# One more product with C on GpSimd, and the softplus chain one state later, in a selective-scan kernel

## Chip, cores and metric

The kernel runs on one core of a Trainium2 chip. The metric is the device time of one execution in microseconds (us), the median of several. Engines are called as the profile calls them: PE (TensorE matmul), PEld (its weight load), DVE (VectorE), ACT (ScalarE), POOL (GpSimd), SP (the queue of SyncE, which issues the DMAs).

## What is computed

A state-space block (Mamba in both directions, over two token orders), twice, then attention, then a mixture of experts. The change touches only the first, which is the selective scan. For each of DI = 512 channels and DS = 16 states:

```python
delta = softplus(dt @ dw + db)
def step(h, t):
    d_t, B_t, C_t, x_t = t
    dA = exp(d_t[..., None] * A)
    h = dA * h + (d_t * x_t)[..., None] * B_t[:, None, :]
    y = einsum('bds,bs->bd', h, C_t)
```

followed by `y * silu(z) @ op`, a layer norm of the sum of both directions, and a residual. `dt`, `B` and `C` come from one small projection of the convolved and gated input (`dbl = xc @ xp`).

## The kernel before

**Tiling.** The 8 sequences of 768 tokens are cut into halves of 384 (a chunk). A layer has 4 stages (two token orders, each forward and then back), a stage has 16 chunks, and there are 2 layers: 128 chunks, each of which is one round of `round_` on every engine. In a round the scan of chunk `cur` runs, and beside it the next chunk `nxt` and the one after, `nn`, are prepared and the previous one, `prv`, is closed. Work in back stages differs: the sum with the forward direction, the layer norm and the residual belong to the close of a back chunk alone.

**A round.** It is a loop over the 16 states s. For each state:

- POOL makes `dbx` = `du` * B (L599, one instruction of 128x1536) into one of 4 buffers. It may be up to four states ahead of the scan.
- ACT makes four tiles of the decay exp(delta*A) (L974, `make_a`, n = 4s to 4s+3) into two PSUM banks, so tile n can only be made once scan n-2 is done. Two tiles of state 1 lie in other banks (`AHEAD`) and are made early, which leaves ACT a long stretch in state 1 for the silu and its table loads.
- DVE runs four scans (L1097), one per block of 128 channels, into `hs` (2 buffers), and between the first and second scan of state s it multiplies the finished state s-1 with C (L1043) into `hc` (2 buffers). C lies widened over 128 partitions in a PSUM bank, written by PE (L631, `widen_c`). So a product of state k stands in the time of state k+1.
- PE adds `hc` into `y_bank` with six 128x512 passes (L645, `add_state`).

Two of the 16 products (`POOL_C`, states 1 and 11) are made by POOL (L540) from a copy of C in SBUF, `c_wide` (one buffer, loaded by SP with `load_c`). DVE may not start state k+2 before POOL's product k is done, since `hs` has two buffers. After product 1 POOL also adds the skip term (L528).

**Order.** Each engine's order of work in a round is written by hand in tables at the head of the file (`PE_LOW`, `ACT_LN`, `POOL_T1`, ...), which say in which state's slot a step is issued; nothing reorders it later. In POOL's slot of state s the order is `dbx(s)`, a product with C, `add_skip`, `prepare(s, nxt)`, `close(s, prv)`. In ACT's slot the steps stand behind the first tile (`take_x`, `normalise`, `prepare`), behind the second (`keep_low`, `close`, `seed`, `prepare_later`), behind the third (the carries) or behind the fourth.

**The chain that is prepared for `nxt`.** Low projection on PE (L702), copied and cast by ACT (L869, L871, `keep_low`); step projection on PE (L712), read by ACT (L860, L861); then softplus as relu(x) + ln(1 + exp(-|x|)) in steps U (L885, exp), W (L888, 1+u), POOL's T1 (L557, first of two), LN (L892), T1 again, V (L900), `delta` (L562), `du` = delta * x (L567). The close of a back chunk has `rstd` on ACT (L945, L947), the multiplication with it on POOL (L575, `POOL_NORM`), the affine step on ACT (L951, `ACT_AFFINE`) and the final addition on POOL.

One wait is quoted, since three engines meet in it:

```python
def normalise(s, ch):                        # ACT, back chunks
    ...
    if s == ACT_AFFINE:
        act.wait_ge(norm_step.sem, norm_step.at(ch.dir, 1))   # POOL's L575
```

Of the kernel before, what the change touches and what calls it, by code (L numbers as in the profile page):

```python
# [34 lines left out]
NLOW = DT0 + DTR  # L35


PE_LOW = 2
PE_STEP = {3: (0, 1), 4: (2, 3)}
PE_OUT = {5: 0, 6: 1}  # L40
PE_VAR = 9
PE_C_FIRST = range(2, 10)
PE_X_FIRST = (1,)
PE_X = {1: (0,), 7: (1,), 8: (2,), 9: (3,)}
PE_CONV = {10: 0, 11: 1, 12: 2, 13: 3}
PE_Z = {14: (0, 1), 15: (2, 3)}

ACT_SILU, ACT_AHEAD = 1, 0
ACT_LOW, ACT_CAST = 3, (11, 14)
ACT_STEP = {4: (0, 1), 5: (2, 3)}  # L50
ACT_U, ACT_W, ACT_LN, ACT_V = 6, 7, 8, 9
ACT_OUT = {6: 0, 7: 1}
ACT_SQUARE, ACT_RSTD, ACT_AFFINE = 8, 10, 13
ACT_X_LATE = 3
ACT_X = {ACT_X_LATE: (0,), 9: (1, 2), 10: (3,)}
ACT_SEED = {10: 0, 11: 1, 12: 2, 13: 3}
ACT_CONV = {11: 0, 12: 1, 13: 2, 14: 3}
ACT_HALO = 14
ACT_SKIP = {14: (0, 1), 15: (2, 3)}

POOL_C = (1, 11)
POOL_SUB, POOL_T1 = (6, 14), (8, 10)
POOL_DELTA, POOL_DU = 11, 12
POOL_NORM, POOL_FINAL = 13, 15
POOL_TAPS, POOL_ROWS = 3, 11

# [100 lines left out]
def mamba(nc, X, ident, eps5, w):  # L167
    with ExitStack() as ctx:
# [77 lines left out]
        NW = 10  # L246
        NC = len(POOL_C)

# [114 lines left out]
        def pool_products(s):  # L363
            return len([k for k in POOL_C if k < s])

# [134 lines left out]
        def _(pool):  # L500
# [23 lines left out]
            def add_skip(ch):  # L524
                k = POOL_C[0]
                pool.wait_ge(skip_made.sem, skip_made.at(ch.g, MC))
                pool.wait_ge(pool_cmul_done.sem, pool_cmul_done.at(ch.g, 1))
                nc.gpsimd.tensor_tensor(hc[:, k % 2], hc[:, k % 2], tmp[:, :, :], ALU.add).then_inc(skip_added.sem, 1)  # L528
# [7 lines left out]
            def times_c(ch, k):  # L536
                pool.wait_ge(c_loaded.sem, c_loaded.at(ch.g, 16 * pool_products(k + 1)))
                pool.wait_ge(scan_done.sem, scan_done.at(ch.g, MC * (k + 1)))
                pool.wait_ge(y_added.sem, y_added.at(ch.g, k - 1))
                nc.gpsimd.tensor_tensor(hc[:, k % 2], hs[:, k % 2, :, 1:], wide(c_wide[:, :]), ALU.mult  # L540
                                        ).then_inc(pool_cmul_done.sem, 1)
# [51 lines left out]
            def round_(cur, nxt, nn, prv):  # L593
                g = cur.g
                pool.wait_ge(du_ready.sem, du_ready.at(g, 1))
                for s in range(DS):
                    pool.wait_ge(b_loaded[s % SLOTS].sem, b_loaded[s % SLOTS].at(g, 16 * (s // SLOTS + 1)))
                    pool.wait_ge(scan_done.sem, scan_done.at(g, MC * (s - 3)))
                    nc.gpsimd.tensor_tensor(dbx_buffer(cur, s)[:, :, 1:], du[:, cur.half], wide(b_wide[:, s % SLOTS, :]), ALU.mult  # L599
                                            ).then_inc(dbx_ready.sem, 1)  # L600
                    if s - 2 in POOL_C:
                        times_c(cur, s - 2)
                    if s - 2 == POOL_C[0]:
                        add_skip(cur)
                    prepare(s, nxt)
                    if prv is not None:
                        close(s, prv)
                    if cur.first and s == POOL_ROWS:
                        centre_w_out(cur)
                    if nn.first and s == POOL_TAPS:  # L610
                        set_taps(nn)
# [8 lines left out]
        def _(pe):  # L620
# [72 lines left out]
            def prepare(s, ch, prv):  # L693
                g, back = ch.g, ch.back
                if s == PE_LOW:
                    pe.wait_ge(xc_ready.sem, xc_ready.at(g, 1))
# [71 lines left out]
            def round_(cur, nxt, nn, prv):  # L768
                for s in range(DS):
                    if s in PE_C_FIRST:  # L770
                        widen_c(cur, s)
                    if s in (POOL_C[0] + 1, POOL_C[0] + 2):
                        add_state(cur, s - 2)
                    beside(s, cur, nxt, nn, prv)
                    if s not in PE_C_FIRST:
                        widen_c(cur, s)
                    if s == 0 and prv is not None:
                        add_state(prv, DS - 1)
                    if s > POOL_C[0] + 1:
                        add_state(cur, s - 1)  # L780
# [9 lines left out]
        def _(act):  # L790
# [14 lines left out]
            def take_x(s, ch):  # L805
                g, half = ch.g, ch.half
                for m in ACT_X.get(s, ()):
                    if m == 0:
# [55 lines left out]
            def keep_low(ch):  # L864
                g, half = ch.g, ch.half
                act.wait_ge(low_made.sem, low_made.at(g, 1))
                act.wait_ge(split_step.sem, split_step.at(g, 0))
                act.wait_ge(b_stored.sem, b_stored.at(g, 0))
                nc.scalar.copy(low[:, :], LOWB[0:NLOW]).then_inc(low_kept.sem, 1)  # L869
                act.wait_ge(c_ready.sem, c_ready.at(g - 1, 0))  # L870
                nc.scalar.copy(bc_parts[:, half, :], LOWB[0:NLOW]).then_inc(split_step.sem, 1)  # L871

# [81 lines left out]
            def start(c0, c1):  # L954
                make_decay(c0)
                for s in range(DS):
                    take_x(s, c0)
                    seed(s, c0, None)
                for s in range(DS):
                    if s == ACT_SILU:  # L960
                        silu(c0, None)
                    take_x(s, c1)
                    seed(s, c1, None)
                    if s == ACT_LOW:
                        keep_low(c0)
                    prepare(s, c0)
                    prepare_later(s, c0)
                    if s == DS - 1:
                        for m in range(MC):
                            read_z(c0, m)  # L970
# [6 lines left out]
            def round_(cur, nxt, nn, prv):  # L977
                g = cur.g
                act.wait_ge(delta_ready.sem, delta_ready.at(g, 1))
                act.wait_ge(decay_step.sem, decay_step.at(cur.stage, 2))  # L980
                for s in range(DS):
                    for c in range(MC):
                        n = s * MC + c
                        if n not in AHEAD:
                            act.wait_ge(scan_done.sem, scan_done.at(g, n - 3 if n - 2 in AHEAD else n - 1))
                            make_a(cur, n).then_inc(a_ready.sem, 1)
                        if c == (3 if s == ACT_SILU else 0):
                            if s == 0 and prv is not None:
                                for m in (2, 3):
                                    read_z(cur, m)  # L990
                            if s == ACT_AHEAD:
                                act.wait_ge(z_read.sem, z_read.at(g, MC))
                                if prv is None:
                                    act.wait_ge(close_free.sem, close_free.at(g - 1, CLOSE))
                                for ahead in AHEAD:
                                    make_a(cur, ahead).then_inc(a_ahead.sem, 1)
                            if s == 0 and nxt.first:
                                make_decay(nxt)
                            if s == ACT_SILU:
                                silu(nxt, cur)  # L1000
                            if s != ACT_X_LATE:
                                take_x(s, nn)
                            if prv is not None:
                                normalise(s, prv)
                            prepare(s, nxt)
                            if s == DS - 1:
                                for m in (0, 1):
                                    read_z(nxt, m)
                        if c == 1:
                            if s == ACT_LOW:  # L1010
                                keep_low(nxt)
                            if prv is not None:
                                close(s, prv)
                            seed(s, nn, prv)
                            prepare_later(s, nxt)
                        if c == 3 and s == ACT_X_LATE:
                            take_x(s, nn)
                        if c == (3 if s == ACT_SILU else 2):
                            if s > 0:
                                save_carry(cur, s - 1)  # L1020
                            elif prv is not None:
                                save_carry(prv, DS - 1)
                        if c == (0 if s == ACT_SILU else 2):
                            put_carry(cur, s + 1) if s < DS - 1 else put_carry(nxt, 0)
# [713 lines left out]
```

## Time and profile before

| | us |
|---|---|
| median of 3 runs (12086.94 to 12089.92) | 12088.02 |
| the profiled execution | 12090.3 |
| its span, first to last instruction | 12088.5 |
| DVE busy in the span | 10884.6 (90%) |
| PE busy | 10981.4 (91%) |
| POOL busy | 8968.5 (74%) |
| ACT busy | 8712.2 (72%) |
| PE's granted clock, mean | 0.976 |

The busy shares are averages over the whole program; the scan fills roughly the first 10670 us, and attention and experts the rest. In a timeline a row that merges several instructions (x4) gives its start, the time from its start to its end, and in brackets the idle time of the engine before it and what ended that.

### The profile page before, as it was taken

The page shows a single profiled execution, that of the slowest core. Times are in us where ns is not written, and L with a number is a line of the kernel's source. Part 1 is how long each engine was busy: PE and PEld are TensorE (multiplying, and loading weights), DVE is VectorE, ACT ScalarE, POOL GpSimd, SP SyncE. Part 2 cuts the span into 40 slices and gives each one's busy share as a digit, 9 for nine tenths or more (in the row PEclk, how much of TensorE's full clock was granted, in tenths as well). Part 3 has the DMA queues.
Part 4 walks back from the last instruction along what each step waited for, and adds up shares of the span by engine and source line. Part 5 has one row for each costly group of instructions (what it writes and reads, how often), then busy time and mean ns, then how long its engine had stood idle before and what let it go on. Part 6 is the DMA issues. An engine that isn't in the chain of part 4 may idle for free. (4 is left out here: it accounts for less than half of the span.)

```text
span 12088.5 us, 144834 instructions
## 1 busy us (share of the span) xinstructions
PE 10981.4 (91%) x30070; PEld 5426.6 (45%) x30070; DVE 10884.6 (90%) x11428; ACT 8712.2 (72%) x16649; POOL 8968.5 (74%) x3404
## 2 busy tenths in 40 slices
PE   7999999999999999989999999999999999977899
PEld 3444444444444444444444444444444444434577
DVE  6999999999999999989999999999999999955333
ACT  6777777877777778777777778777777778731232
POOL 5888888888888888878888888888888888820000
PEclk9999999999999999999999999999999999987999
DMA  2111111111111211111111111121111211110000
GB/s 63 49 51 47 53 57 53 52 56 56 51 50 48 60 51 54 55 50 55 49 51 48 57 56 54 52 60 50 51 50 48 62 52 54 53 32 0 4 9 10
DMA packets 446019, 578.53 MB, mean 48 GB/s; under 512 B 89504, under 2 KB 426320, under 8 KB 445152
## 3 DMA queue, kind: packets, MB, share of 16 engines
q1 hardware_dynamic: 445152, 569.40, 16.4%
q14 instruction: 620, 5.08, 0.1%
q8 instruction: 247, 4.05, 0.1%
HBM read 518.84 MB, written 50.38 MB: 47 GB/s over the span
## 5 line engine op out<-in xcount | busy, mean ns | idle before, releaser
L1097 DVE TENSOR_TENSOR_SCAN hs<-a_bank,dbx 128x384 f32<-128x384 f32 (+1 forms) x7936 | 6994.3, 938 | 301.6 <-ACT a_bank L974 200.0
L599 POOL TENSOR_TENSOR dbx<-du,b_wide 128x1536 f32<-128x1536 f32 x2048 | 5907.1, 2901 | 65.1 <-DVE hs L1097 48.4
L974 ACT ACTIVATE a_bank<-delta,decay 128x384 f32<-128x384 f32 x7936 | 4593.0, 581 | 1744.3 <-DVE hs L1097 1694.0
L645 PE MATMUL y_bank<-hc,ident 128*128 128x512 f32 x12288 | 5760.7, 605 | 0.0
L645 PEld LDWEIGHTS y_bank<-hc,ident 128*128 128x128 f32 x12288 | 2318.3, 193 | 2538.2 <-issue 2316.1
L1043 DVE TENSOR_TENSOR hc<-hs,c_bank 128x1536 f32<-128x1536 f32 x1792 | 3099.9, 1730 | 2.9 <-PE c_bank L631 1.6
L653 PE MATMUL prep_bank<-X,w_in 128*128 128x384 f32 x4144 | 1498.2, 495 | 196.8 <-DVE hs L1097 176.3
L540 POOL TENSOR_TENSOR hc<-hs,c_wide 128x1536 f32<-128x1536 f32 x256 | 743.8, 2905 | 1203.2 <-DVE hs L1097 1203.0
L689 PE MATMUL prep_bank<-xin,tap_diag 128*128 128x384 f32 x3120 | 1116.0, 493 | 62.7 <-ACT prep_bank L842 62.7
L631 PE MATMUL c_bank<-bc_parts,pick 112*128 112x384 bf16 x1792 | 595.8, 332 | 608.3 <-DVE hc L1043 598.5
L653 PEld LDWEIGHTS prep_bank<-X,w_in 128*128 128x128 f32 x4144 | 756.1, 191 | 821.8 <-DVE hs L1097 258.1
L557 POOL TENSOR_TENSOR tmp<-tmp,du 128x1536 f32<-128x1536 f32 x258 | 749.7, 2906 | 217.1 <-DVE hs L1097 112.7
L689 PEld LDWEIGHTS prep_bank<-xin,tap_diag 128*128 128x128 f32 x3120 | 567.5, 189 | 660.7 <-ACT prep_bank L842 247.6
L631 PEld LDWEIGHTS c_bank<-bc_parts,pick 112*128 112x128 bf16 x1792 | 174.0, 97 | 1270.8 <-DVE hc L1043 1135.0
L735 PE MATMUL prep_bank<-sz,w_out 128*128 128x384 f32 x2048 | 703.9, 486 | 4.0 <-issue 4.0
L1693 DVE SCALAR_TENSOR_TENSOR acc<-y_out,weight,acc 128x256 f32<-128x256 f32 x384 | 162.2, 478 | 460.7 <-PE y_out L1534 460.7
L1467 POOL TENSOR_TENSOR held<-X,n 128x768 f32<-128x768 f32 x16 | 29.3, 1831 | 704.1 <-DVE n L1618 704.1
L735 PEld LDWEIGHTS prep_bank<-sz,w_out 128*128 128x128 f32 x2048 | 382.3, 190 | 269.2 <-issue 51.1
L562 POOL TENSOR_TENSOR delta<-delta,tmp 128x1536 f32<-128x1536 f32 x129 | 374.7, 2905 | 95.8 <-ACT delta L900 95.7
L1461 POOL MEMSET moe_mean_w<- 128x128 f32 x1 | 0.2, 206 | 585.2 <-POOLq L1128 585.2
L1592 ACT ACTIVATE hg<-h_bank,b 128x384 f32<-128x384 f32 x256 | 134.9, 578 | 413.9 <-PE h_bank L1525 411.6
L712 PE MATMUL prep_bank<-low,w_step 16*128 16x384 f32 x1032 | 404.8, 511 | 2.2 <-issue 1.0
(165 smaller groups left out, 9956.2 us busy)
## 6 DMA issues: line engine op xcount, KB each, us to landing
b_wide<-bc_scratch SPq DMA_DIRECT2D x2052, 192.0 KB, 3.0
c_wide<-bc_scratch SPq DMA_DIRECT2D x256, 192.0 KB, 4.0
fwd_scratch<-fo SPq DMA_DIRECT2D x64, 384.0 KB, 2.6
fwd_in<-fwd_scratch SPq DMA_DIRECT2D x64, 384.0 KB, 3.5
res_scratch<-fo SPq DMA_DIRECT2D x32, 384.0 KB, 3.1
fwd_in<-res_scratch SPq DMA_DIRECT2D x32, 384.0 KB, 3.6
w_in<-in_L_conv_in_proj SPq DMA_DIRECT2D x9, 1024.0 KB, 5.5
bc_scratch<-low SPq DMA_DIRECT2D x129, 48.0 KB, 2.6
```

The costliest lines, as they stand in the source:

```text
L540: nc.gpsimd.tensor_tensor(hc[:, k % 2], hs[:, k % 2, :, 1:], wide(c_wide[:, :]), ALU.mult).then_inc(pool_cmul_done.sem, 1)
L557: nc.gpsimd.tensor_tensor(tmp[:, :, :], tmp[:, :, :], du[:, half], ALU.add).then_inc(relu_step.sem, 1)
L599: nc.gpsimd.tensor_tensor(dbx_buffer(cur, s)[:, :, 1:], du[:, cur.half], wide(b_wide[:, s % SLOTS, :]), ALU.mult).then_inc(dbx_ready.sem, 1)
L631: nc.tensor.matmul(c_bank[:, 0:HALF], pick[:, s:s + 1].broadcast_to([NLOW, P]), bc_parts[:, ch.half, :], start=True, stop=True).then_inc(c ...
L645: last = nc.tensor.matmul(y_bank[:, c:c + 512], ident[:, :], flat[:, c:c + 512], start=(s == 0), stop=(s == DS - 1))
L653: last = nc.tensor.matmul(to, w_in[:, ch.back, k, m * P:(m + 1) * P], rhs, start=(k == 0), stop=(k == KC - 1))
L689: last = nc.tensor.matmul(CONV[m], tap_diag[:, tap - 1, m, :], xin[:, m, tap:tap + HALF], start=False, stop=(tap == DCONV - 1), skip_group ...
L712: nc.tensor.matmul(STEP[m], w_step[:, m * P:(m + 1) * P], dt_low[:, :], start=True, stop=True).then_inc(step_made.sem, 1)
L735: last = nc.tensor.matmul(OUT[k], w_out[:, m, k * P:(k + 1) * P], turned(ch, sz[:, ch.half, m, :]), start=(m == 0), stop=(m == MC - 1))
L974: return nc.scalar.activation(decay_bank(n)[:, 1:1 + HALF], delta[:, ch.half, c, :], ACT.Exp, scale=decay[:, ch.back, c, s:s + 1])
L1043: nc.vector.tensor_tensor(hc[:, s % 2], hs[:, s % 2, :, 1:], wide(c_bank[:, 0:HALF]), ALU.mult).then_inc(cmul_done.sem, 1)
L1097: nc.vector.tensor_tensor_scan(hs[:, s % 2, c, first:], decay_bank(n)[:, first:1 + HALF], dbx_buffer(cur, s)[:, c, first:], 0.0, ALU.mult, ...
```

## The change

- `POOL_C` becomes (1, 6, 11): POOL makes the product of state 6 too, and DVE and PE (`widen_c`) leave it out. New table `POOL_C_SLOT`: POOL issues product 1 in slot 4 (was 3), product 6 in slot 9, product 11 in slot 13 (as before). The skip addition follows product 1 into slot 4.
- POOL's T1 moves from slots 8 and 10 to 9 and 11, `delta` from 11 to 12, `du` from 12 to 13.
- ACT: W from slot 7 to 8, LN from 8 to 9, V from 9 to 10 (behind the second tile).
- PE: the low projection moves from state 2 to state 1. In state 3 the step projections and whatever else stands beside come ahead of `widen_c(3)`, and `add_state(1)` comes behind it.
- ACT: `keep_low` is cut in two: the copy in state 2 behind the second tile, the cast (`cast_low`) in state 2 behind the fourth; before, both stood in state 3 behind the second tile. The first `take_x` moves in state 3 from behind the fourth tile to behind the first.

```diff
-PE_LOW = 2
+PE_LOW = 1
-PE_C_FIRST = range(2, 10)
+PE_C_FIRST = (2, 4, 5, 6, 7, 8, 9)
-ACT_LOW, ACT_CAST = 3, (11, 14)
+ACT_LOW, ACT_CAST = 2, (11, 14)
-ACT_U, ACT_W, ACT_LN, ACT_V = 6, 7, 8, 9
+ACT_U, ACT_W, ACT_LN, ACT_V = 6, 8, 9, 10
-ACT_X_LATE = 3
-ACT_X = {ACT_X_LATE: (0,), 9: (1, 2), 10: (3,)}
+ACT_X = {3: (0,), 9: (1, 2), 10: (3,)}
-POOL_C = (1, 11)
-POOL_SUB, POOL_T1 = (6, 14), (8, 10)
-POOL_DELTA, POOL_DU = 11, 12
+POOL_C = (1, 6, 11)
+POOL_C_SLOT = {4: 1, 9: 6, 13: 11}
+POOL_SUB, POOL_T1 = (6, 14), (9, 11)
+POOL_DELTA, POOL_DU = 12, 13
...
-                    if s - 2 in POOL_C:
-                        times_c(cur, s - 2)
-                    if s - 2 == POOL_C[0]:
-                        add_skip(cur)
+                    if s in POOL_C_SLOT:
+                        times_c(cur, POOL_C_SLOT[s])
+                        if POOL_C_SLOT[s] == POOL_C[0]:
+                            add_skip(cur)
...
-                    if s in (POOL_C[0] + 1, POOL_C[0] + 2):
+                    if s == POOL_C[0] + 1:
                         add_state(cur, s - 2)
                     beside(s, cur, nxt, nn, prv)
                     if s not in PE_C_FIRST:
                         widen_c(cur, s)
+                    if s == POOL_C[0] + 2:
+                        add_state(cur, s - 2)
...
                 nc.scalar.copy(low[:, :], LOWB[0:NLOW]).then_inc(low_kept.sem, 1)
+
+            def cast_low(ch):
+                g, half = ch.g, ch.half
                 act.wait_ge(c_ready.sem, c_ready.at(g - 1, 0))
                 nc.scalar.copy(bc_parts[:, half, :], LOWB[0:NLOW]).then_inc(split_step.sem, 1)
...
-                            if s != ACT_X_LATE:
-                                take_x(s, nn)
+                            take_x(s, nn)
...
-                        if c == 3 and s == ACT_X_LATE:
-                            take_x(s, nn)
+                        if c == 3 and s == ACT_LOW:
+                            cast_low(nxt)
```

## Rows read from the trace of the kernel before

**Rows 1.** Windows, scan's stretch: us, busy PE, PEld, DVE, ACT, POOL; clock, DMA, GB/s.

```profile
225.00:10672.00 10447.00, 9622.54 (x25393) 4533.63 (x25393) 10216.03 (x10167) 8223.06 (x15876) 8835.81 (x3328) 0.99 0.18 53
```

**Rows 2.** DVE's scans by line, same stretch; its products, durations min/median/max.

```profile
L1097 DVE TENSOR_TENSOR_SCAN hs<-a_bank,dbx 128x384 f32<-128x384 f32 (+1 forms) x7869 | 6935.3, 938 | 216.2 <-ACT a_bank L974 114.9 <-POOL dbx L599 68.9 <-issue 1.8
...
L1043 DVE TENSOR_TENSOR hc<-hs,c_bank x1792: 1721/1728/1756, 141.2 to 10666.3; 128x1536 f32<-128x1536 f32 x200
```

**Rows 3.** Timeline of DVE, a forward round (starts at 1024.28), states 3 to 5.

```profile
1040.42 1.73 DVE L1043 TENSOR_TENSOR hc<-hs,c_bank 128x1536 f32<-128x1536 f32 x1
...
1044.04 2.66 DVE L1097 TENSOR_TENSOR_SCAN hs<-a_bank,dbx 128x385 f32<-128x385 f32 x3 [1.02 <-ACT a_bank L974]
...
1051.74 1.73 DVE L1043 TENSOR_TENSOR hc<-hs,c_bank 128x1536 f32<-128x1536 f32 x1
1053.39 3.50 DVE L1097 TENSOR_TENSOR_SCAN hs<-a_bank,dbx 128x385 f32<-128x385 f32 x4
1056.81 1.73 DVE L1043 TENSOR_TENSOR hc<-hs,c_bank 128x1536 f32<-128x1536 f32 x1
```

**Rows 4.** Timeline of a back round (starts at 2343.09): the low projection and its reader.

```profile
2350.39 1.48 ACT L799 ACTIVATE xc<-xc 128x1536 f32<-128x1536 f32 x1
...
2357.11 2.75 PE L702 MATMUL prep_bank<-xc,w_low 128*112 128x384 f32 x8
...
2360.05 0.48 ACT L869 COPY low<-prep_bank 112x384 f32<-112x384 f32 x1 [0.75 <-PE prep_bank L702]
...
2364.29 0.96 DVE L1097 TENSOR_TENSOR_SCAN hs<-a_bank,dbx 128x385 f32<-128x385 f32 x1 [0.54 <-POOL dbx L599]
```

**Rows 5.** POOL after product 1, the back round; then a round that sets taps.

```profile
2355.34 2.91 POOL L540 TENSOR_TENSOR hc<-hs,c_wide 128x1536 f32<-128x1536 f32 x1 [7.23 <-DVE hs L1097]
...
2361.26 8.63 POOL L599 TENSOR_TENSOR dbx<-du,b_wide 128x1536 f32<-128x1536 f32 x3
2369.84 0.91 POOL L548 TENSOR_TENSOR low<-low,bc_parts 64x384 f32<-64x384 f32 x1
...
1284.83 3.06 POOL L515 TENSOR_TENSOR tap_diag<-ident,taps 128x512 f32<-128x512 f32 x3
...
1291.03 0.96 DVE L1097 TENSOR_TENSOR_SCAN hs<-a_bank,dbx 128x384 f32<-128x384 f32 x1 [2.71 <-POOL dbx L599]
```

**Rows 6.** Timeline around product 11, forward round, POOL and DVE.

```profile
1086.64 2.90 POOL L540 TENSOR_TENSOR hc<-hs,c_wide 128x1536 f32<-128x1536 f32 x1 [1.34 <-DVE hs L1097]
...
1092.43 3.50 DVE L1097 TENSOR_TENSOR_SCAN hs<-a_bank,dbx 128x385 f32<-128x385 f32 x4
```

**Rows 7.** Timeline of ACT and DVE in states 9 and 10, back round.

```profile
2392.10 1.48 ACT L900 ACTIVATE delta<-delta 128x1536 f32<-128x1536 f32 x1
2393.47 0.58 ACT L974 ACTIVATE a_bank<-delta,decay 128x384 f32<-128x384 f32 x1
...
2398.62 3.50 DVE L1097 TENSOR_TENSOR_SCAN hs<-a_bank,dbx 128x385 f32<-128x385 f32 x4
...
2398.80 0.56 ACT L974 ACTIVATE a_bank<-delta,decay 128x384 f32<-128x384 f32 x1
```

**Rows 8.** The same in a forward round: the tile of scan 42.

```profile
1077.48 0.57 ACT L974 ACTIVATE a_bank<-delta,decay 128x384 f32<-128x384 f32 x1
```

**Rows 9.** Timeline of the back round around product 11, POOL, ACT and DVE.

```profile
2403.68 6.25 DVE L1097 TENSOR_TENSOR_SCAN hs<-a_bank,dbx 128x385 f32<-128x385 f32 x7
...
2406.55 2.90 POOL L540 TENSOR_TENSOR hc<-hs,c_wide 128x1536 f32<-128x1536 f32 x1 [1.34 <-DVE hs L1097]
2409.42 1.54 POOL L575 TENSOR_TENSOR fo<-fo,fwd_in 128x768 f32<-128x768 f32 x1
...
2410.99 1.30 ACT L951 ACTIVATE fo<-fo,ln_b,ln_w 128x384 f32<-128x384 f32 x2
2412.21 0.56 ACT L974 ACTIVATE a_bank<-delta,decay 128x384 f32<-128x384 f32 x1
...
2412.80 3.77 DVE L1097 TENSOR_TENSOR_SCAN hs<-a_bank,dbx 128x385 f32<-128x385 f32 x4
```

More of the change, by code:

```diff
@@ L965, in start @@
                         keep_low(c0)
+                        cast_low(c0)
                     prepare(s, c0)
```

## The prediction

> **What bounds the kernel now.** Start with the windows: in the scan's stretch of 10447 us DVE is busy 10216 us (98%), PE 9623 (92%), POOL 8836 (85%), ACT 8223 (79%) [rows 1]. So nearly every microsecond of a round is one of DVE's, and the change takes work from DVE. A part of the 2% left is what the groups by line call idle ahead of the scans: 216.2 us, of which ACT's decay tiles end 114.9 and POOL's dbx 68.9 [rows 2]. PE is next to the bound and works in order, so it has to be watched too.
>
> The timeline of DVE gives the unit. In a quiet state the products start 5.07 us apart (1051.74 and 1056.81), and the four scans between take 3.42 (1053.39 to 1056.81) [rows 3]. So a state with a product lasts 5.06 us and one without 3.42; a product is worth 1.64, less than its own 1.73, because starts overlap ends. A scan starts 0.855 after the one before (3.42 / 4). States 3 and 4 are not quiet: from product 2 to product 4 pass 11.32 us (1040.42 to 1051.74) where two quiet states take 10.14 [rows 3]. 1.18 us of DVE is lost there in this forward round.
>
> The timelines of ACT, PE and POOL say why. xc is ready at 2351.87 (2350.39 + 1.48), but the low projection starts only at 2357.11 and ends at 2359.86, and ACT, which wants it in state 3, stands 0.75 us; in the forward round a scan of state 3 is 1.02 late on ACT. And dbx(4), queued on POOL behind product 1 and the skip, starts at 2361.26, 5.92 after product 1 did, and the first scan of state 4 is 0.54 late on it [rows 3, 4, 5]. In the 8 rounds that set the taps of the next stage, 3.06 us more stand ahead of dbx(4) and the scan is 2.71 late [rows 5].
>
> **The change, part by part.** Costs are per round; 64 rounds close a forward chunk and 64 a back chunk.
>
> *Product 6 off DVE:* -1.64 in each round, if POOL has it done when state 8 begins. State 7 is then 3.42 long. POOL starts a product 0.30 after the next state's first scan (the fourth of the seven scans from 2403.68 starts at 2406.25, product 11 at 2406.55), multiplies for 2.90 [rows 9], and DVE starts 0.13 after such a release (dbx(4) ends at 2364.16, the scan is at 2364.29 [rows 4, 5]); together 3.33. It fits by 0.1. Does POOL stand ready? Count from the start of product 1, t = 0, some 0.3 after state 2 began, with 2.87 for each 128x1536 instruction (2406.55 to 2409.42 [rows 9]): product 1 and skip to 5.9, dbx 5 and 6 to 11.6, the small subtraction 0.9 [rows 5] to 12.5, dbx 7 and 8 to 18.3, then dbx 9, which waits for the end of state 5 (3.42 + 3 x 5.06 - 0.3 = 18.3), to about 21.4. State 6 ends at 23.4. So 2 us are spare. If that cover were gone, every microsecond more would be DVE's. PE drops one widening of C.
>
> *States 3 and 4.* Low in state 1 starts when xc is ready, 2351.87, and takes 2.75: done at 2354.6. ACT takes it behind the second tile of state 2, the state in which product 1 starts at 2355.34, with no wait; its copy (0.48) and the cast fit one each between tiles. The steps then stand on PE ahead of `widen_c(3)`, which waits for product 2 anyhow and is queued behind them, wanted only in state 4. And dbx(4) is made during the 7.23 us in which POOL waits for state 1 [rows 4, 5]. Nothing of the loss seems to be left. I take -1.15 in every round, a little under the forward round's 1.18, and -2.71 more in the 8 rounds with taps: -22 us in all. Bounds: 0 if each wait returns elsewhere, 1.18 at most.
>
> *LN in state 9.* LN takes 1.37, as V does (2392.10 to 2393.47). It stands now ahead of the second tile, which started 0.51 ahead of V at 2391.59; with LN at 2392.96, and usable 0.59 later (2412.21 to 2412.80 [rows 9]) at 2393.55. The scan comes at 2398.62 - 5.06 = 2393.56 [rows 7]. Nothing, by a hair; bounds 0 and 0.1.
>
> *V in state 10.* It goes between the seed and the tile of scan 42. Forward: that tile starts at 1077.48 [rows 8]; 1.37 later, plus 0.59, it is usable at 1079.44, and the scan comes at 1079.57 (product 5 at 1056.81, four states on, plus 1.65 and 0.87). Free. Back: rstd's two functions stand in the same state, and the tile starts only at 2398.80. With V it is usable at 2400.76; the scan would come at 2398.62 + 0.87 = 2399.49 [rows 7]. +1.27. Bounds 0 and 1.37.
>
> *du in slot 13.* POOL's order there is dbx 13, product 11, `du`, in back rounds the norm, then dbx 14. Forward: from the start of product 11 to the first scan of state 14 pass 1092.43 + 3 x 0.855 - 1086.64 = 8.36 [rows 6]; POOL now needs 3 x 2.87 + 0.03 + 0.13 = 8.77. +0.40; bounds 0 and 1.1, if POOL were 0.7 late to product 11. Back: the norm (L575) starts 2.87 later than the 2409.42 it started at, and ACT's affine step, which waits for it and started at 2410.99, 0.03 after its end, moves by the same 2.87. The next decay tile is queued behind the affine step (2412.21), and DVE's scan already started only when that was usable (2412.80) [rows 9]. So DVE loses the whole 2.87; dbx 14 hides behind that. Queued behind the stalled ACT are seed 3 and through it conv 3 and z on PE; they keep their distance to the scans. Bounds: 0, were the norm ahead of `du`, and 2.87 plus its 1.54; I take what the rows give.
>
> *SP and the rest.* `load_c` for state 6 goes into slot 3, waits for product 1 (t = 2.9) and has `load_b(7)` queued behind it, but dbx 7 is at t = 12.5. The third `load_c` waits for product 6; the store of B behind it has four slots to spare. `centre_w_out` in slot 11 of 8 rounds (by its 1024 elements about 1.9) finds POOL only 0.7 ahead of product 11 when the count above is carried on: +10 us in all.
>
> **Sum.** Forward -1.64 -1.15 +0.40 = -2.39, times 64 = -153. Back -1.64 -1.15 +1.27 +2.87 = +1.35, times 64 = +86. Taps -22, w_out +10. Together -79 us, from a span of 12088.5 (1.8 under its own run's 12090.3, and 0.5 over the median): 12010.
>
> DVE's products took 1721 to 1756 ns while POOL was busy 85% of the time [rows 1, 2]; were that whole spread POOL's doing, it would be 0.5 us a round over 14 products for 69 us of POOL's work, and the added 2.9 us are a twentieth of it. The Trainium skill, in "Perfetto Trace Analysis", section Optimizing Scalar/DVE Operations, warns that GpSimd and DVE share a read port, "so offloading operations between those two might not help"; its "GPSIMD Engine Reference", section Specifications, narrows that to DVE instructions in a two-port mode or with two inputs in SBUF. By the first the gain of product 6 would be doubtful; by the second nothing happens, as one input of each scan and product lies in PSUM.
>
> **Rivals.**
>
> 1. *The penalties in back rounds don't bind.* If ACT and POOL absorbed both, 64 x 4.14 = 265 would not be paid: 11745. Against it: both tiles in question start with no idle time before them in the rows. Chance 0.05.
> 2. *One of them doesn't bind.* Without V's, 12010 - 81 = 11929; without the norm's, 12010 - 184 = 11826. Chance 0.15, most of it the first.
> 3. *POOL comes late to product 6*, and DVE waits at the start of state 8. It costs nothing until POOL is 2 us late, and then 1 us costs 128; 0.6 beyond that point the change is slower than before, at 1.5 it is 12202. For it: POOL is busy some 90% then. Against: the count. Chance 0.08.
> 4. *The shuffle of PE and ACT does not do what it says*: PE holds ACT at another place (its projection for a forward close in state 7, read behind the second tile, has little to spare), and the 1.15 and the taps don't come back: 12010 + 147 + 22 = 12179. Chance 0.07.
> 5. *Small new waits* of 0.4 to 0.8 us a round, of DVE on POOL or ACT: 12061 to 12112. Chance 0.13.
> 6. *A shared port* stretches DVE: by the bound above 0.02 us a round, 3 us, inside the forecast.
>
> **How the numbers follow.** The forecast with its own range, 11970 to 12060, has 0.52. 8 in 10 needs the better part of rival 2 (11929) and rival 5: 11920 to 12120. A measurement of this kernel tells 0.2% (24 us) from no change, that is 12064 and 12112. Faster: 0.52 + 0.05 + 0.15 and a bit of rival 5, 0.74. Same: the rest of rival 5, 0.13. Slower: rivals 3 and 4, 0.13.
>
> **What would show it.** In the profile after: L1043 1664 times instead of 1792 and POOL's product 384 times instead of 256; no wait of ACT on the low projection; no scan late in states 3 and 4; forward rounds about 78.5 us instead of 80.85, back rounds about 84 instead of 82.7; in back rounds a late scan in state 10 (1.3) and a second in state 13 (3.0 or so), both released by ACT, with ACT's affine step waiting for POOL's norm; in forward rounds 0.4 on POOL's dbx ahead of state 14. The prediction is wrong if DVE waits for POOL's product ahead of state 8, if back rounds come out shorter than before, or if the time lost in states 3 and 4 is still there.

## The result, and the profile after

The changed kernel takes 12211.15 us (median of 4 runs, 12206.82 to 12233.82) against 12088.97 before: slower by 1.05%, ratio 1.0105 with a 95% interval of 1.0087 to 1.0122. The profiled execution took 12209.99, its span 12208.2. 12010 was forecast; the direction was wrong and the time outside the range.

DVE's groups by line in the scan's stretch of the changed kernel (busy, mean ns, idle before and what ended it):

```profile
L1102 DVE TENSOR_TENSOR_SCAN hs<-a_bank,dbx 128x384 f32<-128x384 f32 (+1 forms) x7867 | 6921.0, 938 | 366.7 <-ACT a_bank L980 291.4 <-POOL dbx L599 40.5 <-issue 1.2
L1048 DVE TENSOR_TENSOR hc<-hs,c_bank 128x1536 f32<-128x1536 f32 x1650 | 2857.6, 1732 | 171.9 <-PE c_bank L631 91.4 <-PE y_bank L645 77.1 <-DVE hs L1102 2.3
```

Against [rows 2]: the products did leave DVE, and neither they nor the scans got slower. But the scans' idle time rose from 216.2 to 366.7, more than all of it ACT's (114.9 to 291.4, while POOL's dbx fell from 68.9 to 40.5), and the products themselves wait now, 171.9 us in all, 168.5 of them on PE. No such wait on PE was forecast.

The starts of each state's first scan, summed over the rounds of the two traces, put the difference where it belongs (after minus before, us). Forward and back are the kinds of the closed chunk. The forecast counts 64 rounds of each; measured are 65 forward rounds (the very first, which closes nothing, among them) and 62 back ones, as the last round has no next start and is left out (4 us):

| states | forecast, forward | measured | forecast, back | measured |
|---|---|---|---|---|
| 7 (product 6) | -105 | -108 | -105 | -103 |
| 3 and 4 | -85 | -35 | -85 | -51 |
| 9 and 10 (LN, V) | 0 | +4 | +81 | +77 |
| 13 (`du`, norm) | +31 | +31 | +189 | +175 |
| 14 and 15 | 0 | +9 | 0 | +118 |
| others | 0 | -3 | 0 | +6 |
| sum | -159 | -102 | +80 | +222 |

Two rows are wrong, states 14 and 15 in back rounds and states 3 and 4 in both kinds. The timeline shows the first in a back round of the changed kernel, on POOL, ACT, PE and DVE around state 13:

```profile
2326.81 2.90 POOL L540 TENSOR_TENSOR hc<-hs,c_wide 128x1536 f32<-128x1536 f32 x1 [1.68 <-DVE hs L1102]
2329.66 2.90 POOL L567 TENSOR_TENSOR du<-delta,xc 128x1536 f32<-128x1536 f32 x1
2332.53 1.54 POOL L575 TENSOR_TENSOR fo<-fo,fwd_in 128x768 f32<-128x768 f32 x1
...
2334.10 1.30 ACT L956 ACTIVATE fo<-fo,ln_b,ln_w 128x384 f32<-128x384 f32 x2 [3.49 <-POOL fo L575]
2335.32 0.56 ACT L980 ACTIVATE a_bank<-delta,decay 128x384 f32<-128x384 f32 x1
2335.91 3.76 DVE L1102 TENSOR_TENSOR_SCAN hs<-a_bank,dbx 128x384 f32<-128x384 f32 x4 [3.24 <-ACT a_bank L980]
...
2327.89 2.20 PE L689 MATMUL prep_bank<-xin,tap_diag 128*128 128x384 f32 x6
2329.94 0.33 PE L631 MATMUL c_bank<-bc_parts,pick 112*128 112x384 bf16 x1
2330.10 2.74 PE L645 MATMUL y_bank<-hc,ident 128*128 128x512 f32 x6
2336.53 3.60 PE L689 MATMUL prep_bank<-xin,tap_diag 128*128 128x384 f32 x6 [3.69 <-ACT prep_bank L844]
2339.96 0.33 PE L631 MATMUL c_bank<-bc_parts,pick 112*128 112x384 bf16 x1
2340.16 0.48 ACT L829 COPY xc<-prep_bank 128x384 f32<-128x384 f32 x1 [1.45 <-PE prep_bank L689]
2340.48 1.75 DVE L1048 TENSOR_TENSOR hc<-hs,c_bank 128x1536 f32<-128x1536 f32 x1 [0.81 <-PE c_bank L631]
```

`du` stands ahead of the norm, the affine step waits for the norm, the scan is 3.24 late on the tile queued behind it: that is the forecast chain of [rows 9], and its size. Then comes what was not in it. PE waits 3.69 us for the seed behind the same stall, and the six passes of conv 3 take 3.60 us where the six of the conv a state earlier took 2.20. The widened C is queued behind them, and product 13 waits 0.81 for it; ACT waits 1.45 for conv 3.

The windows show why. Each row has the stretch, its length, the busy time of PE, its weight loads, DVE, ACT and POOL, each with its instructions in brackets, then PE's granted clock, the DMA share and GB/s. The first goes over that slow conv, the second and third over state 3 of two back rounds; the last is the one with no fall:

```profile
2336.50:2339.90 3.40, 3.37 (x6) 1.86 (x7) 3.02 (x4) 1.79 (x5) 3.40 (x3) 0.58 0.17 58
...
2455.50:2458.50 3.00, 2.98 (x5) 1.44 (x6) 3.00 (x4) 1.88 (x4) 3.00 (x2) 0.50 0.10 34
2368.50:2371.50 3.00, 3.00 (x8) 1.39 (x8) 3.00 (x4) 2.00 (x4) 3.00 (x2) 1.00 0.14 51
```

During the slow conv the clock is 0.58 of full on average. The full clock is 2.4 GHz, and the lower level, 0.50, is 1.2 GHz. In state 3 PE now idles twice, ahead of the steps and ahead of C, and in some rounds the clock falls and in others not. The timeline of PE and DVE, first a round without, then one with:

```profile
2366.19 1.55 PE L712 MATMUL prep_bank<-low,w_step 16*128 16x384 f32 x4 [1.47 <-ACT xin L817]
2368.39 0.34 PE L631 MATMUL c_bank<-bc_parts,pick 112*128 112x384 bf16 x1 [0.64 <-DVE hc L1048]
2368.56 5.32 PE L645 MATMUL y_bank<-hc,ident 128*128 128x512 f32 x12
...
2453.33 1.55 PE L712 MATMUL prep_bank<-low,w_step 16*128 16x384 f32 x4 [1.55 <-ACT xin L817]
2455.52 0.50 PE L631 MATMUL c_bank<-bc_parts,pick 112*128 112x384 bf16 x1 [0.63 <-DVE hc L1048]
2455.81 6.82 PE L645 MATMUL y_bank<-hc,ident 128*128 128x512 f32 x12
...
2460.17 1.75 DVE L1048 TENSOR_TENSOR hc<-hs,c_bank 128x1536 f32<-128x1536 f32 x1 [1.30 <-PE y_bank L645]
```

The gaps are alike (1.47 and 0.64, 1.55 and 0.63), yet `add_state` of states 1 and 2 takes 5.32 in the first and 6.82 in the second, and there product 3, which needs state 1 added, is 1.30 late. Over the whole trace the two kinds of round separate cleanly. In 59 of 128 rounds `add_state(1)` meets the lower clock and takes 4.30 us in mean; in the other 69 it takes 2.74. State 4 is 6.5 us long in mean in the first and 5.06 or 5.07 in every one of the others. Conv 3 takes over 3 us in 61 of the 62 back rounds of the table; in the kernel before it did so in none.

The Trainium skill says in "TensorE: Matmul & The Clock Gate", Part 1, that a gate passes all of the clock's pulses or half of them by how busy the engine has been of late, and that the number of slow matmuls at a kernel's start varies from run to run. The rows show both levels; here both outcomes stand within one run.

The trace of the kernel before had the same thing in plain sight: in the forward round of [rows 3] the clock falls, in the back round of [rows 4] it does not. The timeline of PE there:

```profile
1035.34 0.50 PE L631 MATMUL c_bank<-bc_parts,pick 112*128 112x384 bf16 x1 [2.60 <-DVE hc L1043]
1035.63 4.25 PE L645 MATMUL y_bank<-hc,ident 128*128 128x512 f32 x6
1039.72 2.75 PE L702 MATMUL prep_bank<-xc,w_low 128*112 128x384 f32 x8
...
2354.36 0.34 PE L631 MATMUL c_bank<-bc_parts,pick 112*128 112x384 bf16 x1 [2.60 <-DVE hc L1043]
2354.54 2.74 PE L645 MATMUL y_bank<-hc,ident 128*128 128x512 f32 x6
```

The windows over the same two places, of the kernel before, with the clock where it stood above:

```profile
1036.00:1043.00 7.00, 7.00 (x17) 3.15 (x16) 7.00 (x8) 3.49 (x8) 6.54 (x3) 0.81 0.01 2
2354.00:2361.00 7.00, 5.50 (x15) 2.54 (x15) 7.00 (x8) 5.12 (x11) 5.51 (x2) 1.00 0.00 0
```

After an idle 2.60 us the same six passes take 4.25 in one round and 2.74 in the other (`add_state(0)` was slow in some 70 of the 128 rounds, `add_state(1)` in none). That is why the scan of state 3 was 1.02 late in the forward round and not in the back one, a difference that the prediction saw and did not ask about.

### The profile page after: what moved, and what is told of

Its sections match the earlier page's. It is cut to its first block and busy times, and to the rows that moved or that the text cites. A ratio compares the mean times of both kernels' runs of the same rounds, so it can differ in the third digit from the quotient of the medians.

```text
span 12208.2 us, 145146 instructions
## 1 busy us (share of the span) xinstructions
PE 11073.7 (91%) x29942; PEld 5454.8 (45%) x29942; DVE 10689.1 (88%) x11300; ACT 8704.3 (71%) x16649; POOL 9335.7 (76%) x3532
## 5 line engine op out<-in xcount | busy, mean ns | idle before, releaser
L1048 DVE TENSOR_TENSOR hc<-hs,c_bank 128x1536 f32<-128x1536 f32 x1664 | 2881.8, 1732 | 171.9 <-PE c_bank L631 91.4
L540 POOL TENSOR_TENSOR hc<-hs,c_wide 128x1536 f32<-128x1536 f32 x384 | 1114.9, 2903 | 909.3 <-DVE hs L1102 908.8
L689 PE MATMUL prep_bank<-xin,tap_diag 128*128 128x384 f32 x3120 | 1234.2, 535 | 299.0 <-ACT prep_bank L844 299.0
L689 PEld LDWEIGHTS prep_bank<-xin,tap_diag 128*128 128x128 f32 x3120 | 601.3, 205 | 979.7 <-ACT prep_bank L844 546.1
L631 PE MATMUL c_bank<-bc_parts,pick 112*128 112x384 bf16 x1664 | 560.8, 337 | 175.1 <-DVE hc L1048 172.3
```

Of the source, the lines that this page charges most:

```text
L631: nc.tensor.matmul(c_bank[:, 0:HALF], pick[:, s:s + 1].broadcast_to([NLOW, P]), bc_parts[:, ch.half, :], start=True, stop=True).then_inc(c ...
L689: last = nc.tensor.matmul(CONV[m], tap_diag[:, tap - 1, m, :], xin[:, m, tap:tap + HALF], start=False, stop=(tap == DCONV - 1), skip_group ...
L1048: nc.vector.tensor_tensor(hc[:, s % 2], hs[:, s % 2, :, 1:], wide(c_bank[:, 0:HALF]), ALU.mult).then_inc(cmul_done.sem, 1)
```

## The experiments

Theory A: what the prediction missed is PE's clock, which falls where the change makes PE idle. Theory B: it is the order of the queues alone (or another part of the change), and the clock has nothing to do with it.

The tool for most of them is a run of short matmuls of zeros into `y_bank`, which add nothing but keep PE at work (`nought` is a tile that POOL fills with zeros at the start):

```python
def keep_busy(count):
    for _ in range(count):
        nc.tensor.matmul(y_bank[:, 0:512], nought[:, 0:P], nought[:, :], start=False, stop=False,
                         skip_group_check=True)
```

### Zeros ahead of conv 3 (warm13)

```diff
+                    if s == 13 and prv is not None and prv.back:
+                        keep_busy(17)
                     beside(s, cur, nxt, nn, prv)
```

> PE gets 17 short matmuls of zeros (added to y_bank, so nothing of the result changes) ahead of conv 3 in state 13 of rounds that close a back chunk, where it stood idle 3.7 us. Theory A, the clock: PE's clock halves while it idles behind the late seed, conv 3 then takes 3.6 us instead of 2.2, and the widened C of state 13, queued behind it, comes late. Then conv 3 is back near 2.2, state 14 of back rounds at 5.1 to 5.3 instead of 6.65, and the time 12090 to 12115, with state 13 still 8.6 long. Theory B, the queue alone: conv 3 is late because its seed is late, whatever the clock; the time stays at 12211 and state 14 at 6.65.

Measured: 12130.97 (ratio to before 1.0034, 1.0021 to 1.0047). The timeline of PE in the same round:

```profile
2319.07 3.83 PE L629 MATMUL y_bank<-nought 128*128 128x512 bf16 x17
2322.93 2.20 PE L696 MATMUL prep_bank<-xin,tap_diag 128*128 128x384 f32 x6
2324.97 0.33 PE L638 MATMUL c_bank<-bc_parts,pick 112*128 112x384 bf16 x1
```

And its window over conv 3, clock in the same place:

```profile
2322.80:2326.50 3.70, 3.68 (x12) 1.96 (x12) 3.55 (x5) 3.18 (x9) 3.70 (x3) 1.00 0.16 53
```

That is 16 us above theory A's range and 80 below theory B's. Conv 3 takes 2.20 at clock 1.00 and is slow in none of the 62 back rounds, with the stall of state 13 unchanged (+175 against before). States 14 and 15 of back rounds are back at 5.06 each: all of the 118 us. That is A. The gain is smaller than 118, because state 4 of the back rounds lost 47 more than in the changed kernel: all 62 of them now had the fall in state 3, where 23 had it before.

### Zeros in state 3 (warm3)

```diff
+                    if s == 3:
+                        keep_busy(7)
                     beside(s, cur, nxt, nn, prv)
+                    if s == 3:
+                        keep_busy(3)
```

> The changed kernel with 7 short matmuls of zeros on PE ahead of the step projections of state 3 and 3 behind them. Theory A (clock): the wait of product 3 on y_bank in state 4 (1.3 to 1.4 us in about half the rounds) comes from add_state(1) at half clock after PE's idle 1.5 and 0.6 us; it goes, state 4 is 5.06 in all rounds, 12211 - 80 = 12130. Theory B: add_state(1) is late by its place behind the skip addition; the same 12211, or a little more as the zeros stand in the queue.

Measured: 12112.57 (1.0019, 1.0009 to 1.0029). DVE's products in its groups by line:

```profile
L1061 DVE TENSOR_TENSOR hc<-hs,c_bank 128x1536 f32<-128x1536 f32 x1650 | 2854.8, 1730 | 83.5 <-PE c_bank L638 79.1 <-DVE hs L1115 2.6
```

The 77.1 us on `y_bank` are gone, `add_state(1)` is slow in no round, state 4 is 5.06 in mean in both kinds, and states 3 and 4 give back 86 us forward and 83 back against before: the forecast's 85. A again, 17 us better than expected.

### Both (warm_both)

> The changed kernel with both sets of zero matmuls on PE (17 ahead of conv 3 in back rounds, 10 in state 3). Theory A (the clock is the whole error of the prediction): what is left is the prediction's own sum, 12010, give or take 15. If something else was missed that these two hide or share, it comes out above 12030.

Measured: 12000.57 (0.9925, 0.9908 to 0.9942), 9 us under the forecast. Forward rounds sum to -154 against before and back ones to +66. So the two falls together are worth 211 us by these runs (12211.15 less 12000.57), of which 83 lie in states 3 and 4 and 118 in states 14 and 15 of back rounds. The prediction was 201 too low: the falls explain all of it, and its other terms were together some 9 us too high. That 118 + 83 is 201 as well is a coincidence.

### The old order of PE in state 3 (c3first)

```diff
-PE_C_FIRST = (2, 4, 5, 6, 7, 8, 9)
+PE_C_FIRST = (2, 3, 4, 5, 6, 7, 8, 9)
...
-                    if s == POOL_C[0] + 1:
+                    if s in (POOL_C[0] + 1, POOL_C[0] + 2):
                         add_state(cur, s - 2)
                     beside(s, cur, nxt, nn, prv)
...
-                    if s == POOL_C[0] + 2:
-                        add_state(cur, s - 2)
```

> The changed kernel with the old order of PE in state 3: the widened C of state 3 and add_state(1) ahead of the step projections. PE then has nothing from the end of add_state(0) to the end of product 2, one idle stretch of about 3.6 us instead of 1.5 and 0.6. Theory A (clock): add_state(1) runs at half clock in nearly every round and product 3 waits 1.4 us or more; the steps come late to ACT besides: 12300 or more. Theory B (queue alone): add_state(1) starts and ends as before the change, only ACT waits 1.5 for the steps and a scan of state 4 is up to 0.4 late: 12160 to 12240.

Measured: 12456.44 (1.03, 1.0283 to 1.0317). No zeros here, only one long gap in place of two short ones, and the time goes where A says. State 4 is 7.7 us long in mean in forward and 8.1 in back rounds. In a typical round PE idles 3.66 ahead of C, which then takes 0.50, and `add_state(1)` takes 4.27 to 4.28; it is slow in 116 of 128 rounds. The products' waits on PE rise from 168.5 to 249.3 us, and ACT's late tiles from 291.4 to 423.2. A part of the loss is of the queue, since the steps now come late to ACT; no run separates it from the clock's part.

### C of state 13 ahead of conv 3 (c13first)

```diff
-PE_C_FIRST = (2, 4, 5, 6, 7, 8, 9)
+PE_C_FIRST = (2, 4, 5, 6, 7, 8, 9, 13)
```

> The changed kernel with PE widening C of state 13 ahead of conv 3 instead of behind it. Theory A (clock): product 13 of DVE waits no more (0.8 to 1.1 us a back round), but conv 3 still takes 3.6 us and ACT reads it late, so a part moves to ACT's tiles: 12130 to 12175. Theory B (queue alone): everything that state 14 and 15 lost in back rounds comes back, 12211 - 118 = 12093.

Measured: 12277.04 (1.0155, 1.0138 to 1.0172), worse than either theory said.

```profile
L1102 DVE TENSOR_TENSOR_SCAN hs<-a_bank,dbx 128x384 f32<-128x384 f32 (+1 forms) x7864 | 6918.6, 938 | 434.2 <-ACT a_bank L980 359.8 <-POOL dbx L599 40.6 <-issue 1.2
L1048 DVE TENSOR_TENSOR hc<-hs,c_bank 128x1536 f32<-128x1536 f32 x1650 | 2855.7, 1731 | 161.7 <-PE y_bank L645 143.8 <-PE c_bank L631 12.8 <-DVE hs L1102 1.9
```

The product's wait on C went (91.4 to 12.8), but conv 3 stayed slow (3.73 in the median back round) and ACT, which reads it, handed nearly all of it on to its tiles (291.4 to 359.8): states 14 and 15 gained 11 us, not the 118 of B. What was lost is state 4 of back rounds, 73 us worse: 60 of them had the fall in state 3, where 23 had it in the changed kernel. Neither theory expected that. Moving the victim out of the queue does not help when the slow work has other readers.

### `du` one slot later (du14)

```diff
-POOL_DELTA, POOL_DU = 12, 13
+POOL_DELTA, POOL_DU = 12, 14
```

> The changed kernel with POOL's du one slot later (14), behind the norm and dbx 14. Both theories: state 13 of back rounds falls from 8.64 to 5.75, forward rounds lose the 0.4 ahead of state 14. Theory A adds that PE idles no more ahead of conv 3, so its clock stays up and state 14 falls to 5.1 too: 12211 - 175 - 31 - 118 = 11887. If the 1.6 us of state 14 came from something else in the change (product 6, V), they stay: 12005.

Measured: 12010.62 (0.9932, 0.9916 to 0.9949): faster than both, but 124 short of what was expected.

```profile
L1102 DVE TENSOR_TENSOR_SCAN hs<-a_bank,dbx 128x384 f32<-128x384 f32 (+1 forms) x7868 | 6904.4, 937 | 151.1 <-ACT a_bank L980 99.8 <-POOL dbx L599 16.1 <-POOL hc L540 2.5
L1048 DVE TENSOR_TENSOR hc<-hs,c_bank 128x1536 f32<-128x1536 f32 x1650 | 2855.6, 1731 | 212.5 <-PE y_bank L645 210.9 <-PE c_bank L631 1.6
```

States 13, 14 and 15 gave exactly what was said: -31 and -9 in forward rounds, -175, -99 and -18 in back ones against the changed kernel. So the stall and all that followed it hang on this one slot. But the waits on `y_bank` grew from 77.1 to 210.9: the fall in state 3 now hits 127 of 128 rounds, up from 59.

### `du` later, and zeros in state 3 (du14_warm3)

> du one slot later on POOL, and the zero matmuls in state 3. Theory A (clock): states 3 and 4 are quiet in every round, which du alone had made worse (state 4 at 6.5 to 7.1 us): 12088 - 290 = 11790 to 11810. Theory B: that the du move made state 4 longer has another cause (POOL's skip later, a queue), and the zeros don't bring it back: above 11900.

Measured: 11791.64 (0.9752, 0.9736 to 0.9769), the fastest of all, 2.5% under the kernel before.

```profile
L1061 DVE TENSOR_TENSOR hc<-hs,c_bank 128x1536 f32<-128x1536 f32 x1650 | 2851.6, 1728 | 4.6 <-PE y_bank L652 2.9 <-PE c_bank L638 1.6
```

210.9 us of waits on `y_bank` became 2.9, and the fall is left in 2 rounds of 128. What state 4 had lost in du14 was the clock.

### Only the moves of PE and ACT (shuffle_only)

The kernel before with the low projection, its copy and cast, the first `take_x` and the steps at their new places, and the rest as it was.

> The kernel before with only the moves of PE and ACT in states 1 to 3 (low, cast, first x, steps ahead of the widened C), no third product on POOL, product 1 and softplus in their old slots. The wait of ACT on low and the late scan of state 3 (0.5 us a round) go; POOL's dbx(4) stays late in state 4 (0.2 to 0.6). Theory A (clock): PE idles in state 3 here too and add_state(1) is slow in some rounds: between 12030 and 12120. Theory B: 12088 - 64 - 20 = about 12005.

Measured: 12122.06 (1.0027, 1.0017 to 1.0037). Scans wait 23.9 us on ACT where they waited 114.9 [rows 2], so the moves do what they are for; but the products wait 89.4 on `y_bank`, where they waited for nothing, and POOL's late dbx costs 111.7, up from 68.9. The time is 2 us above theory A's range and 117 above theory B's. Taken alone this half of the change costs 0.3%: it wins 91.0 us on ACT, and loses 89.4 through the fall that its gaps bring (105 of 128 rounds) and 42.8 on dbx.

### Zeros in the kernel before (warm_before)

```diff
                     beside(s, cur, nxt, nn, prv)
+                    if s == 2:
+                        keep_busy(5)
```

> The kernel before with 5 zero matmuls on PE at the end of state 2, in the idle 1.4 us ahead of the widened C of state 3, and nothing else. Theory A: add_state(1) already ran at full clock in every round there, so the zeros have nothing to give: 12088 within 12. If the zeros helped in some other way (say, by keeping weights or a bank ready), this kernel too would get faster by 0.5% or more.

Measured: 12169.39 (1.0064, 1.0048 to 1.0081), slower, which the expectation missed. In a forward round the timeline of PE shows it:

```profile
1048.41 4.31 PE L652 MATMUL y_bank<-hc,ident 128*128 128x512 f32 x6
1052.56 2.75 PE L709 MATMUL prep_bank<-xc,w_low 128*112 128x384 f32 x8
1055.36 1.03 PE L629 MATMUL y_bank<-nought 128*128 128x512 bf16 x4
1056.23 0.33 PE L638 MATMUL c_bank<-bc_parts,pick 112*128 112x384 bf16 x1
```

The fall ahead of `add_state(0)` comes before the zeros, PE has no gap left where they stand, and they push C and all behind it back by 1 us. The fall is in 78 of the 128 rounds; in these state 4 is about 6.1 us long, where the rounds with the fall in the kernel before had 5.2, and in the others it stays at 5.5. So zeros by themselves gave nothing here, and in a full queue they cost their length. They did not stand in the gap ahead of `add_state(0)`, where this kernel's fall begins, so what they would give there is open.

### Due work in the gap instead of zeros (du14_x2)

```diff
-PE_X_FIRST = (1,)
-PE_X = {1: (0,), 7: (1,), 8: (2,), 9: (3,)}
+PE_X_FIRST = (2,)
+PE_X = {2: (0,), 7: (1,), 8: (2,), 9: (3,)}
```

> du one slot later, and the first x projection of the chunk after next moved on PE from state 1 to state 2, behind add_state(0), so that due work fills the idle stretch ahead of the step projections, with no zeros. Theory A (clock): state 4 becomes quiet, but PE now idles some 2.9 us in state 1 ahead of low; where the clock falls there, low ends 2 us later and ACT's copy in state 2 is late by up to 1. Between 11790 (no fall) and 11950. Theory B: as du14, 12010.

Measured: 11948.52 (0.9883, 0.9866 to 0.9899). State 4 came back to within 7 us (forward) and 9 us (back) of the kernel before, but the gap went to state 1. The timeline of PE in a back round:

```profile
2313.53 4.33 PE L702 MATMUL prep_bank<-xc,w_low 128*112 128x384 f32 x8 [2.90 <-ACT xc L801]
```

The window over these passes:

```profile
2313.60:2317.60 4.00, 4.00 (x8) 2.07 (x9) 4.00 (x5) 3.62 (x4) 2.51 (x2) 0.63 0.00 0
```

Low takes 4.33 instead of 2.75 and ACT's copy of it is late; state 2 lost 115 us over all rounds. 62 us better than du14, at the upper edge of theory A's range, and without any extra work.

## Why the prediction was wrong

**Product 6.** Right: -211 us of a forecast -210, and DVE never waited for POOL's product ahead of state 8. No sign of a shared port: the products' mean went from 1730 to 1732 ns with POOL 4% busier (8968.5 to 9335.7).

**V in state 10, `du` ahead of the norm, `du` ahead of dbx 14.** Right in mechanism and size: +77 of +81, +175 of +189, +31 and +9 of +31. The +10 for w_out stand half in each of the last two forecasts; in the trace they came to some 1 us (0.27 more in state 13 of four back rounds). du14 undid the last two and gave them back to the microsecond.

**States 3 and 4: "Nothing of the loss seems to be left."** The step that failed first: of the 169 us that it was to give back (the taps' 22 included), 86 came. The old waits did go (warm3 shows it), but the moves opened gaps of 1.5 and 0.6 us on PE, ahead of `add_state(1)`. The prediction counted PE's work at its full-clock durations and asked only whether PE was late, not whether it had gone idle. `add_state(1)` under the fall took 1.56 us longer (4.30 for 2.74), and product 3 had less than that to spare. Cost 83 us, shown by warm3. The prediction had named time still lost in states 3 and 4 as a sign of being wrong, and the sign came.

**"Queued behind the stalled ACT are seed 3 and through it conv 3 and z on PE; they keep their distance to the scans."** The step that failed worst, and turned the sign. They do not: PE, after waiting 3.7 us for seed 3, ran at the lower clock in 61 of 62 back rounds. Conv 3 took 3.60 for 2.20, and everything behind it (C of state 13, ACT's read) arrived late to a stage that had no slack left. Cost 118 us, shown by warm13.

**The rivals.** Rival 3 (POOL late to product 6) did not happen. Rival 4 named PE and ACT but the wrong place (a forward close in state 7) and no clock. Rivals 1 and 2 did not happen, as both penalties were paid. Rival 5 had small waits on POOL or ACT, not on PE; rival 6, a shared port, did not show. None of the rivals was the true one, and the chances of forecast and rivals add up to 1, which left nothing for a cause that was not on the list, although the forward and back rounds of the kernel before differed at just this point.

**Left open.** Which rounds get the fall after the same gaps. In state 3 it was 59 of 128 in the changed kernel, 99 in warm13, 94 in c13first and 127 in du14, whose state 3 is the same instruction for instruction; only the timing of the rounds around it differs. Conv 3, after the same 3.7 us, was slow in 61 of 62 back rounds of the changed kernel and in 28 of c3first's. No run separates what in that timing decides it.

## What to carry to other kernels

When a schedule moves a stall, or opens a gap, ahead of PE's work, price PE's next matmuls at half clock as well as at full, and look at the granted clock of that stretch before anything else: the same instruction group with two durations in different rounds of one trace is the sign. A wait of PE can then cost more than its own length, as it can slow what comes after. Prefer an order in which PE always has due work to do; where none is to be had, a short run of harmless matmuls in a true gap can pay (du14_warm3: 2.5% under the kernel before), but in a full queue it costs its length.

## What was not expected of the hardware

- The clock fell after gaps as short as 1.55 and 0.63 us with 1.5 us of step projections between them, and in other rounds did not after the same gaps. In the kernel before it did both too, after 2.60 us with 1.1 to 1.3 us of idle time and four matmuls ahead of them. Even one gap of 3.65 us or more left the clock at 1.00 in 11 of c3first's 128 rounds.
- The granted clock had no value but 1.00 and 0.50 in the changed kernel's trace; the values between, as 0.58 of the slow conv, are means over a stretch.
- The mean granted clock of a run says how much of this there is: 0.976 before, 0.966 after, 0.962 in du14, 0.960 in c3first, 0.987 with both sets of zeros. It is no ranking by itself, as du14 with 0.962 is faster than the kernel before.
